# Attention in groups of four units, quarter-width denominator tiles, reciprocals by way of DMA

### What does this kernel compute?

```python
q = (einsum('btk,ok->bto', x, Wq) / scale).reshape(b, t, 16, 64)   # kk, v alike
att = softmax(einsum('bthd,bshd->bhts', q, kk), axis=-1)
o = einsum('bhts,bshd->bthd', att, v).reshape(b, t, k)
x = layernorm(x + einsum('btk,ok->bto', o, Wu) + bu)
x_scale = max(amax(abs(x)), 1e-6) / 127
acc = int8(round(x / x_scale)) @ weight_q.T
x = layernorm(x + acc * x_scale * weight_scale + bias)
```

### What was edited?

Attention goes in rounds of four units. Each round has four score steps; the values of the four units before, then their denominators, stand between them, and a chunk's matmuls stand in runs of four. The ones block shrinks from 64 to 32 columns: four tiles side by side take the two heads of two units, so that a denominator arrives as two partial sums in two rows. VectorE copies the rows out, two DMAs spread them over 128 partitions, VectorE adds and inverts, one DMA writes the result to DRAM and two read it back, broadcast over 64 partitions each. The two ScalarE activations for the reciprocal are gone. There are 7 exponential buffers for 5; of three staging buffers two stay, but the first 24 loads have eight more in the key tile that is still empty. Loads for the second sequence are issued one by one, each cast two rounds later.

```diff
-NE = 5
-NST = 3
+NE = 7
+NST = 2
+N_WIDE = 24
+BUFFER = [i % (NST + 8) if i < N_WIDE else i % NST for i in range(len(LOADS))]
...
+U_SLOTS = [("u0", 0, 4), None, ("u0", 4, 8), None, ("u1", 0, 4), None, ("u1", 4, 8), None]
+F_SLOTS = [("tr", 0, 8), None, ("f0", 0, 4), ("f0", 4, 8), ("f1", 0, 4), None, ("f1", 4, 8), None]
...
 def attention(seq, fill):
...
+    for q in range(128):
+        n = n0 + 4 * q
+        yield ("scores", n)
+        yield from fill.slot(slots[2 * q], 2)
+        if q % 4 == 2 and q >= 4:
+            yield ("recip", n // 16 - 1)
+        yield ("scores", n + 1)
+        if q > 0:
+            yield ("values", n - 4)
+        yield ("scores", n + 2)
+        if q > 0:
+            yield ("dens", n - 4)
+            if q % 4 == 0:
+                yield ("dens_out", n // 16 - 1)
+        yield ("scores", n + 3)
+        yield from fill.slot(slots[2 * q + 1], 2)
+        if q % 4 == 3 and q >= 4:
+            yield ("normalise", n // 16 - 1)
...
+                elif what == "dens_out":
...
+                    s.dma_start(out=den_cols[:, 0:8], in_=den_rows[0:64:32, :]
+                                ).then_inc(den_cols_in, 16)
+                    s.dma_start(out=den_cols[:, 8:16], in_=den_rows[64:128:32, :]
+                                ).then_inc(den_cols_in, 16)
+                elif what == "recip":
...
+                    s.dma_start(out=rec_dram.rearrange("h (k j) -> (h k) j", j=8),
+                                in_=rec_cols[:]).then_inc(rec_out, 16)
+                    s.wait_ge(rec_out, 16 * (m + 1))
+                    for h in range(2):
+                        s.dma_start(out=rden[64 * h:64 * h + 64, :],
+                                    in_=rec_dram[h:h + 1, :].to_broadcast([64, 512])
+                                    ).then_inc(rden_in, 16)
...
+            def dens(n):
...
+                if n % 16 == 0 and m >= 1:
+                    te.wait_ge(den_dve, m)
+                for i in (n, n + 2):
+                    first, last = i % 16 == 0, i % 16 == 14
+                    for k in range(4):
+                        mm = te.matmul(den_ps[32 * k:32 * k + 32, :], ones[:],
+                                       exp_tile(i + k // 2)[:, 512 * (k % 2):512 * (k % 2) + 512],
+                                       start=first, stop=last, tile_position=(0, 32 * k),
+                                       skip_group_check=True)
+                mm.then_inc(dens_pe, 1)
...
-                    sc.activation(out=lnd[:], in_=den_ps[:], func=AF.Ln).then_inc(ln_act, 1)
...
-                    sc.activation(out=rden[:], in_=lnd[:], func=AF.Exp, scale=-1.0
-                                  ).then_inc(recip_act, 1)
...
+            def dens_out(m):
+                v.wait_ge(dens_pe, 4 * (m + 1))
...
+                v.tensor_copy(out=den_rows[:], in_=den_ps[:]).then_inc(den_dve, 1)
+
+            def recip(m):
+                v.wait_ge(den_cols_in, 32 * (m + 1))
+                v.tensor_tensor(out=den_cols[:, 0:8], in0=den_cols[:, 0:8],
+                                in1=den_cols[:, 8:16], op=ALU.add).then_inc(sum_dve, 1)
...
+                v.reciprocal(out=rec_cols[:], in_=den_cols[:, 0:8]).then_inc(recip_dve, 1)
```

More of the change, by code:

```diff
@@ L46 @@
 CAST = {what: i + 1 for i, what in enumerate(LOADS)}
+N_WIDE = 24
+BUFFER = [i % (NST + 8) if i < N_WIDE else i % NST for i in range(len(LOADS))]
+BEFORE = [max((j for j in range(i) if BUFFER[j] == b), default=None)
+          for i, b in enumerate(BUFFER)]
+USE = [BUFFER[:i].count(b) for i, b in enumerate(BUFFER)]
 def v_groups(seq):
@@ L80, in __init__ @@
     def __init__(self):
-        self.norms = [[], []]
+        self.norms = [[], [], []]
         self.ends = [[], [], []]
@@ L90, in slot @@
             if hi == 8 and piece == "u1":
-                self.norms[1].append(c)
+                self.norms[lag].append(c)
                 if c + 1 < 32:
@@ L98, in slot, with attention_slots @@
         self.norms.append([])
[L103 to L112, removed]
+U_SLOTS = [("u0", 0, 4), None, ("u0", 4, 8), None, ("u1", 0, 4), None, ("u1", 4, 8), None]
+F_SLOTS = [("tr", 0, 8), None, ("f0", 0, 4), ("f0", 4, 8), ("f1", 0, 4), None, ("f1", 4, 8), None]
+def attention_slots(seq):
+    out = [[] for _ in range(73)]
+    for tg in range(1, 4):
+        c0 = 16 * seq + 4 * (tg - 1)
+        for kind, c in chunk_blocks(c0, c0 + 3, c0 - 1 if tg > 1 else None, False):
+            out += [[(c, *part, 0)] if part else []
+                    for part in (U_SLOTS if kind == "U" else F_SLOTS)]
+    return out
 def whole_pieces(blocks):
@@ L121, in whole_pieces, with load @@
             yield from ((c, "tr"), (c, "f0"), (c, "f1"))
+def load(u):
+    yield ("load", u)
+    yield ("cast", u)
 def projections(seq, fill):
@@ L127, in projections @@
         for u in range(N_SEQ0):
-            yield ("load", u)
+            yield from load(u)
         yield ("xres", 0)
@@ L142, in projections @@
             for t in range(4):
-                yield ("load", CAST["wk", 1, t] - 1)
+                yield from load(CAST["wk", 1, t] - 1)
         if g == 31:
             for t in range(4, 8):
-                yield ("load", CAST["wk", 1, t] - 1)
+                yield from load(CAST["wk", 1, t] - 1)
         if 32 <= g < 64 and g % 4 == 3:
-            yield ("load", CAST["wq", 1, (g - 32) // 4] - 1)
+            yield from load(CAST["wq", 1, (g - 32) // 4] - 1)
         if pieces and (g % 4 == 3 or g % 4 == 1 and pieces[0][1] == "tr"):
@@ L157, in attention @@
     n0 = 512 * seq
[L158 to L177, removed]
+    slots = attention_slots(seq)
+    early = []
+    if seq == 0:
+        first = CAST["x", 1, 0, 0] - 1
+        early = ([(4 + 3 * i, first + i) for i in range(8)] +
+                 [(68 + 6 * i, first + 8 + i) for i in range(4)] +
+                 [(100 + 6 * i, first + 12 + i) for i in range(4)])
+    for q in range(128):
[16 more added lines that the diff above has]
+            yield ("normalise", n // 16 - 1)
+        for at, u in early:
+            if q == at:
+                yield ("load", u)
+            if q == at + 2:
+                yield ("cast", u)
+    yield from fill.slot(slots[256], 2)
     yield ("values", n0 + 508)
-    yield ("values", n0 + 510)
+    yield ("dens", n0 + 508)
+    yield ("dens_out", n0 // 16 + 31)
     yield ("recip", n0 // 16 + 31)
@@ L235, in build_program @@
     ident = nc.dram_tensor("ident", [128, 128], BF16, kind="ExternalInput").ap()
+    rec_dram = nc.dram_tensor("rec_dram", [2, 512], F32, kind="Internal").ap()
     out = nc.dram_tensor("out", [NSEQ, T, D], F32, kind="ExternalOutput").ap()
@@ L248, in build_program @@
         stage = [sb(f"stage{i}", 1024, F32) for i in range(NST)]
-        exp4 = sb("exp4", 1024, BF16)
-        lnd = sb("lnd", 512, F32)
+        exp_more = sb("exp_more", 3072, BF16)
+        den_rows = sb("den_rows", 512, F32)
+        den_cols = sb("den_cols", 16, F32)
+        rec_cols = sb("rec_cols", 8, F32)
         rden = sb("rden", 512, F32)
@@ L260, in build_program @@
         ident_sb = sb("ident_sb", 128, BF16)
-        ones = sb("ones", 64, BF16)
+        ones = sb("ones", 32, BF16)
         nhalf = sb("nhalf", 1, F32)
@@ L280, in build_program @@
         setup_pool = S("setup_pool")
-        stage_in = [S(f"stage_in{i}") for i in range(NST)]
+        stage_in = [S(f"stage_in{i}") for i in range(NST + 8)]
         cast_pool = S("cast_pool")
@@ L287, in build_program @@
         exp_act = S("exp_act")
-        values_pe = S("values_pe")
-        ln_act = S("ln_act")
-        recip_act = S("recip_act")
+        dens_pe = S("dens_pe")
+        den_dve = S("den_dve")
+        den_cols_in = S("den_cols_in")
+        sum_dve = S("sum_dve")
+        recip_dve = S("recip_dve")
+        rec_out = S("rec_out")
+        rden_in = S("rden_in")
         norm_dve = S("norm_dve")
@@ L306, in exp_tile @@
             i = n % NE
-            return exp4.ap() if i == 4 else wring[:, 4096 + 1024 * i:4096 + 1024 * i + 1024]
+            if i < 4:
+                return wring[:, 4096 + 1024 * i:4096 + 1024 * i + 1024]
+            return exp_more[:, 1024 * (i - 4):1024 * (i - 4) + 1024]
         def proj_bank(g):
@@ L328, in staged @@
         def staged(u):
-            s = stage[u % NST]
+            b = BUFFER[u]
+            if b >= NST:
+                return k_sb.ap().bitcast(F32)[:, 1024 * (b - NST):1024 * (b - NST) + 1024]
+            s = stage[b]
             return s.ap().bitcast(I8)[:, 0:1024] if LOADS[u][0] == "w8" else s[:]
@@ L348, in sync_program @@
                     u = at[0]
-                    if u >= NST:
-                        s.wait_ge(cast_pool, u - NST + 1)
+                    if BEFORE[u] is not None:
+                        s.wait_ge(cast_pool, BEFORE[u] + 1)
                     s.dma_start(out=staged(u), in_=load_source(LOADS[u])
-                                ).then_inc(stage_in[u % NST], 16)
```

(56 more changed lines are left out.)

### What did one profiled run look like?

One profiled execution on the slowest core, in us unless ns is written; L12 is line 12 of the kernel. 1 busy time (PEld: TensorE's weight loads), 2 busy tenths in 40 slices (PEclk: granted clock), 3 DMA queues, 4 the chain that ended last, 5 costly groups with the idle time before them and its releaser, 6 DMA issues.

```text
span 1629.9 us, 26805 instructions; the slowest of 8 cores (1625.4 to 1629.9 us)
## 1 busy us (share of the span) xinstructions
PE 1479.7 (91%) x8960; PEld 533.4 (33%) x8960; DVE 521.6 (32%) x768; ACT 1103.1 (68%) x1249; POOL 301.3 (18%) x294
## 2 busy tenths in 40 slices
PE   5999988898999999999999998889999999999843
PEld 1444422222333333333444432223333333333311
DVE  0112100003434343444455410001433433343565
ACT  0111299997999999998111129999999999999500
POOL 3323100004111221312332200000211221021141
PEclk8999999999999999999999999999999999999977
DMA  8544100003011110201532000000000100100110
GB/s 247 166 130 129 27 1 1 1 1 130 27 40 66 40 40 27 78 27 65 156 104 94 37 14 1 1 1 14 27 27 27 40 27 27 40 27 27 40 52 39
DMA packets 23746, 84.07 MB, mean 52 GB/s; under 512 B 2752, under 2 KB 3776, under 8 KB 23616
## 3 DMA queue, kind: packets, MB, share of 16 engines
q1 hardware_dynamic: 23616, 82.36, 15.4%
HBM read 65.57 MB, written 16.78 MB: 51 GB/s over the span
## 4 chain that ended last, share of the span: by engine, by line
PE 73%; ACT 10%; issue 6%; DVE 4%; DMA 4%; POOL 1%; ACTq 0%; SPq 0%; DVEq 0%; POOLq 0%
PE sc_ps L491 16%; PE sc_ps L476 14%; PE op_ps L510 13%; PE den_ps L520 10%; ACT wring L595 7%; PE p_ps L561 7%; PE p_ps L554 6%; PE sc_ps L436 6%; DMA stage<-x_f 2%; ACT exp L595 2%; ACT rden L608 2%; DMA stage<-wv 1%; PE sc_ps L561 1%; DVE z L692 1%; PE p_ps L557 1%
## 5 line engine op out<-in xcount | busy, mean ns | idle before, releaser
L595 ACT ACTIVATE wring<-sc_ps 128x1024 bf16<-128x1024 f32 x820 | 806.0, 1027 | 74.8 <-PE sc_ps L493 73.5
L491 PE MATMUL sc_ps<-unit,k_sb 64*128 64x512 bf16 x1024 | 394.0, 386 | 60.7 <-ACT wring L595 39.6
L493 PE MATMUL sc_ps<-unit,k_sb 64*128 64x512 bf16 x1024 | 396.9, 388 | 0.0
L512 PE MATMUL op_ps<-wring,v_sb 128*64 128x512 bf16 x820 | 272.0, 393 | 0.0
L510 PE MATMUL op_ps<-wring,v_sb 128*64 128x512 bf16 x820 | 271.9, 393 | 0.0
L520 PE MATMUL den_ps<-wring,ones 128*64 128x512 bf16 x820 | 262.1, 381 | 0.0
L522 PE MATMUL den_ps<-wring,ones 128*64 128x512 bf16 x820 | 262.0, 381 | 0.0
L491 PEld LDWEIGHTS sc_ps<-unit,k_sb 64*128 64x128 bf16 x1024 | 94.6, 93 | 462.1 <-issue 459.8
L476 PE MATMUL sc_ps<-unit,wring 128*128 128x512 bf16 x1024 | 223.5, 379 | 0.0
L595 ACT ACTIVATE exp<-sc_ps 128x1024 bf16<-128x1024 f32 x204 | 209.4, 1027 | 15.3 <-PE sc_ps L493 14.7
L436 PE MATMUL sc_ps<-wring,unit 128*128 128x512 bf16 x512 | 121.8, 399 | 23.3 <-POOL wring L390 18.7
(11 more groups left out here) (66 smaller groups left out, 1549.6 us busy)
## 6 DMA issues: line engine op xcount, KB each, us to landing
stage<-x_f SPq DMA_DIRECT2D x32, 512.0 KB, 5.8
xb<-x_tm SPq DMA_DIRECT2D x32, 512.0 KB, 3.3
out<-z SPq DMA_DIRECT2D x32, 512.0 KB, 2.6
stage<-wv SPq DMA_DIRECT2D x16, 512.0 KB, 5.2
stage<-wk SPq DMA_DIRECT2D x16, 512.0 KB, 5.7
stage<-wq SPq DMA_DIRECT2D x16, 512.0 KB, 5.6
stage<-wu SPq DMA_DIRECT2D x8, 512.0 KB, 4.8
stage<-w SPq DMA_DIRECT2D x8, 128.0 KB, 2.4
```

Of the source, the lines that this page charges most:

```text
L491: te.matmul(sc_ps[n % 2][:, 0:512], k_sb[0:64, ko:ko + 128], q[0:64, 512 * j:512 * j + 512], start=True, stop=True)
L493: te.matmul(sc_ps[n % 2][:, 512:1024], k_sb[64:128, ko:ko + 128], q[64:128, 512 * j:512 * j + 512], start=True, stop=True).then_inc(scores ...
L512: te.matmul(op[64:128, :], v_sb[:, vo + 64:vo + 128], ex[:, 512:1024], start=first, stop=last, tile_position=(0, 64), skip_group_check=True)
L595: sc.activation(out=exp_tile(n), in_=sc_ps[n % 2][:], func=AF.Exp).then_inc(exp_act, 1)
```

### What were the times without the change?

| what | value |
|---|---|
| time, median of 3 runs | 1634.01 us (1631.39 to 1691.87) |
| time of the profiled execution | 1631.49 us |
| span of its slowest core | 1629.9 us |
| TensorE busy | 1479.7 us, 91% |
| ScalarE busy | 1103.1 us, 68% |
| VectorE busy | 521.6 us, 32% |
| chain that ended last | PE 73%, ACT 10%, issue 6%, DVE 4%, DMA 4% |
| 245 to 300 us, attention without chunks | PE 45.67 us busy of 55, ACT 53.15 |
| 435 to 720 us, attention with chunks | PE 281.05 us busy of 285, ACT 261.80 |

### What did the forecast say?

It took TensorE as the limit in the three quarters with chunk matmuls and ScalarE in the rest; savings of 100, 20 and 5 us, less 16 and a few at the ends, made about -106: 1528 us, range 1495 to 1570.

### What happened to the run time?

The edit saved 3.7% of the run time.

The changed kernel took 0.963 of the time of the kernel before, with a 95% interval of 0.961 to 0.966: about 1572 us against 1631 us. (Two of its four runs took 1613 and 1665 us with one die slowed; they are left out of the ratio, and they are why the plain median is 1592.76 us.) The forecast was 1528 us, 1495 to 1570: the measured time lies 2 us above that range, and 60 us were gained where 106 were forecast.

A forecast was written before the change was run, and what follows sets the result against it.

The forecast's parts named there:

- The costs of the blocks: TensorE's round of four units in attention: scores 1.21 us, values 0.97, narrow denominators 0.54, four chunk matmuls 0.97.
- The two meet, so I take 0.95 per unit: Attention with chunk matmuls: TensorE's round of 3.69 us meets four exponentials at 3.68, so 0.95 us per unit.
- the two activations, 1.24 us of busy time: Attention without chunk matmuls: dropping the reciprocal's logarithm and exponential, 0.60 + 0.64 us per 16 units, saves 20 us.
- 0.13 x 768 = 100 us: Three quarters of attention with chunk matmuls: 0.13 us less for each of 768 units, 100 us saved.
- 1.08 us a unit: Pace before the change where chunk matmuls run: one round of two units took 2.16 us, with TensorE setting the pace.
- The counter-case: Late reciprocal makes VectorE wait at normalisation, holding chunk evictions and TensorE: 2 us in 64 blocks, 128 us, about 1656.
- The ends, 16 us and a few more: Two ends of attention: reciprocal passes three transfers in a row, 8 us each, plus a few queued behind loads.
- The start, 5 us: Start of the kernel: the ten first staging buffers may save 5 us.

### Why was the prediction right in direction and some 45 us too good?

The kernel became 60 us faster, 0.963 of the time before, mainly because narrow denominator tiles shortened a block of TensorE work that stands between score steps, and because ScalarE lost its two activations for the reciprocal. Both lie in one loop of TensorE and ScalarE that paces attention. With the denominator tiles at 64 columns, four array steps per round instead of two, the changed kernel took 1664.3 us, 89 us more and 1.018 of the time before. With the two activations put back as mere load it took 1622.8 us, 49 us more. (Such differences are between ratios to the kernel before, which took 1635 us beside these runs.) The two are more than the 60 us gained, and what the new order and the way through DMA cost inside attention was not measured apart. Attention fell by 76 us; a faster start added 8, and the ends took back 25.

**The costs of the blocks: right.** The forecast gave a round of four units 0.54 us for the narrow denominators and 0.97 for four chunk matmuls. The trace has 0.55 and 0.97. That the rounds without chunk matmuls gain because ScalarE loses its two activations was right too: put back, they lengthened 16 units there from 15.75 to 16.51 us.

**"The two meet, so I take 0.95 per unit": this step failed.** It added TensorE's work in a round (3.69 us) and ScalarE's (3.68) and took the longer with a little over. But neither engine can run further ahead of the other than two buffers allow. There are two score buffers; the score step for one of them waits until the exponential two units back has emptied it, TensorE works in order, and whatever stands between that score step and the next one delays the next one's exponential. The timeline of the changed kernel in the part of attention without chunk matmuls shows the loop (start us, us, engine, line, tiles, count, idle before):

```profile
255.48 2.85 ACT L667 ACTIVATE wring<-sc_ps 128x1024 bf16<-128x1024 f32 x3
...
256.64 0.37 PE L557 MATMUL sc_ps<-unit,k_sb 64*128 64x512 bf16 x1 [0.52 <-ACT wring L667]
...
256.96 0.40 PE L574 MATMUL op_ps<-exp_more,v_sb 128*64 128x512 bf16 x1
...
257.95 0.39 PE L557 MATMUL sc_ps<-unit,k_sb 64*128 64x512 bf16 x1
...
258.49 1.02 ACT L667 ACTIVATE wring<-sc_ps 128x1024 bf16<-128x1024 f32 x1 [0.17 <-PE sc_ps L559]
259.42 2.85 ACT L667 ACTIVATE exp_more<-sc_ps 128x1024 bf16<-128x1024 f32 x3
```

The exponential that starts at 255.48 ends at 256.50. Only then can the score step at 256.64 use its buffer. The values follow for 0.99 us, the next score step comes at 257.95, and its exponential can start at 258.49. From 255.48 to 258.49 are 3.01 us, in which ScalarE alone would have started three exponentials 0.92 apart, 2.76 us. So 0.25 us are lost in each round, with TensorE idle for 0.52 us before the score at 256.64. A round takes 3.94 us without chunks and 3.94 to 4.00 with an up projection, instead of the forecast 3.68 (ScalarE alone) and 3.80 (0.95 a unit). When the values were split into two blocks of two units in the chunkless rounds, 16 units took 14.6 to 14.9 us instead of 15.75, and the kernel took 1552.0 us, 23 less. So ScalarE's own rate did not set the 3.94 us; the long block did.

The kernel before had the same floor. Its chunkless part ran at 3.94 to 3.97 us in rounds without a reciprocal, since a block of values and denominators of 0.97 us stood between two score steps. The forecast had put the two activations, 1.24 us of busy time, in full on the path there, 20 us in all. In a block of 16 units they had cost only 0.74 us (16.49 against 15.75), as part of them fell into time in which ScalarE waited anyway. The chunkless rounds gained 13 us. Where chunks run, the forecast put the two activations at nothing; put back into the changed kernel, they cost 30 us there (792.4 us against 762.4).

**"0.13 x 768 = 100 us" for the rounds with chunks: mis-sized; they gained 63.** These rounds are 184 of four units; they took 4.14 us each where the forecast's 0.95 a unit is 3.80, so together they were 63 us too long (that this is also the gain is chance). Three causes in the trace make up 60 of these. The first is the loop: 16 units with an up projection take 15.86 us where 15.2 were forecast, and at 0.66 us in each of 46 blocks that is 30 us. The second: the four rounds of a quantised matmul are uneven, 3.67, 4.26, 4.75 and 3.94 us, since one of them holds two runs of four chunk matmuls: 16.62 for 16 units, 0.76 more, in 22 blocks 17 us. Both come out of the loop when it is followed step by step with the times of the timeline above, 0.97 us for a run of chunk matmuls, 0.21 for a score step right behind another and 0.56 for a chunk's transposes: 4.00 and 3.93 by turns for an up projection, and 3.68, 4.25, 4.76 and 3.93 for a quantised matmul. That was worked out after the runs; no run took the unevenness away.

Third, eight rounds were held for 1 to 2.5 us each, some 13 us together. In four of them TensorE waited 1.70 us for the normalisation of a finished query group, which stood in VectorE's order behind a chunk's layer norm; in the other four it waited for VectorE to take a chunk tile out, and VectorE had waited 4.5 to 5.7 us for a store to land. One of the first kind:

```profile
470.06 0.68 DVE L770 BATCH_NORM_STATS2 bn_d<-z 128x6 f32<-128x512 f32 x1
470.84 0.21 DVE L772 BATCH_NORM_AGGREGATE mv_d<-bn_d 128x2 f32<-128x12 f32 x1
470.96 0.67 DVE L698 TENSOR_TENSOR unit<-op_ps,rden 128x512 bf16<-128x512 f32 x1
...
471.88 1.02 PE L624 MATMUL p_ps<-wu_sb,unit 128*128 128x512 bf16 x4 [1.70 <-DVE unit L698]
...
473.39 1.02 ACT L667 ACTIVATE wring<-sc_ps 128x1024 bf16<-128x1024 f32 x1 [1.98 <-PE sc_ps L559]
```

The held rounds, too, were read from the trace and not run. The gain fell short by 37 us and not by these 63, and that is luck: the forecast took its 1.08 us a unit from one round, which had no reciprocal in it, but the kernel before took 825.8 us over these 184 rounds, 4.49 each and not 4.32. So there were 31 us more to gain than the forecast knew of.

**The counter-case, a late reciprocal that costs 2 us in each of 64 blocks: it did not come.** Most blocks of 16 units show no hold at all; a late normalisation held TensorE in four, 7 us together. Between the copy of the denominators and the normalisation the order leaves some three rounds, 12 us, and the way through DMA needs about 10.

**The ends, 16 us and a few more: 25.** The changed kernel's chain of waits shows the reciprocal's way through DMA at the end of the second sequence (start us, us, what):

```profile
1460.15 0.69 DVE den_rows L684
1460.97 0.56 SPq L414
1461.57 1.98 DMA den_cols<-den_rows
1464.31 1.38 DMA rec_dram<-rec_cols
1465.76 0.50 SPq L428
1466.31 3.32 DMA rden<-rec_dram
...
1470.33 0.80 DVE z L778
1471.13 0.61 DVE xqT L752
1471.74 0.41 issue
1472.15 6.25 PE sc_ps L631 x16
```

The transfers take 6.7 us and the steps between them bring it to 10; VectorE waits for it, in order, before the next chunk's work that needs no reciprocal. At the end of the first sequence it is the queue's order: the next loads stand behind the reciprocal's transfers.

```profile
727.96 0.02 SPq L426
...
728.56 0.59 SPq L428
...
729.24 5.53 DMA stage<-x_f
...
734.91 1.17 POOL unit L456
...
736.13 3.57 PE p_ps L631 x8
```

With the way through DMA left out for the last block of each sequence, which is then normalised with the block before's reciprocals, the kernel took 1554.7 us, 20 less; middle and tail came to 203.7 and 106.1 us, against 203.0 and 101.6 in the kernel before. So 20 of the 25 us are the reciprocal's way through DMA; the 5 us left in the tail were not traced.

**The start, 5 us: 8.** In the first 40 us the slowest core moved 308 GB/s instead of 246, as ten staging buffers let transfers run on while GpSimd converts; no run changed the buffers alone (busy time of each engine in that stretch, granted clock, DMA share, GB/s; kernel after):

```profile
0.00:40.00 40.00, 20.62 (x73) 8.03 (x75) 2.58 (x4) 3.72 (x6) 19.68 (x25) 0.96 0.93 308
```

### What carries over to other kernels?

Where two engines hand a double-buffered tile back and forth, don't compare sums of work: write down when each step may start and follow it round by round. Here five numbers of the trace (0.92 from one exponential to the next, 1.02 for one, 0.14 to react, 0.32 + block for the score step, 0.54 from score to exponential) gave 4.30 us a round with 64-column denominator tiles, where 4.33 was measured, and 3.68 with the values split in two, where 3.62 to 3.67 was in most rounds. With two buffers it counts what stands between one score step and the next, and two long blocks in a row cost more than one (4.33 us against 3.94); so spread work in short pieces even if that costs more changes of kind. And a latency that is hidden in the steady state is paid in full where the loop ends: put the next stage's loads and the work that doesn't need the result ahead of it in each engine's order.

### What did the runs show of the hardware beyond that?

Exponentials of 128x1024 last 1.02 us each but start 0.92 apart when nothing holds them: successive activations overlap by about 0.1 us, and a wait forfeits that overlap too, so that 0.17 us of visible idle time cost 0.25. In the long unbroken rows of the kernel with split values their median is 1.14 us, and they still start 0.92 apart: there the length of one says little about the pace.

Four tiles of 32 columns that read four different 128x512 halves of exponentials took no longer than two of 64 columns: eight matmuls in 0.55 us, against 0.99 for eight of 64 columns. The Trainium skill, TensorEngine Tiling (Array Packing), "PSUM Bottleneck", warns that tiling speeds TensorE up but not the emptying of PSUM; this case agrees in part. With the narrow tiles alone neither engine's own rate was the limit, at 3.94 us a round; only when the values were split as well did ScalarE's emptying of the two score buffers set the pace, at 14.6 to 14.9 us for 16 units.

TensorE's granted clock averaged 0.99 to 1.00 of full speed, the 2.4 GHz level, through attention before and after, though TensorE's busy share there fell from 93 or 94% to 87 or 88%. It was not at that level throughout: near the start of each sequence's attention it fell to 0.5, the 1.2 GHz level, and once more in each kernel: before at 397.4 us, within a wait of TensorE of 6.19 us, after at 1211.2 us, just after one of 1.70 us; that round took 6.42 us. With the two activations put back it fell seven times inside attention, each time just after a wait of 1.04 or 1.70 us. Most waits of that length were followed by none, so a wait alone does not tell when it falls.
